# Keys spread over the blocks of a gathering stage, and a sine feed-forward layer joined with its LayerNorm

**Profile.** How to read it: one execution, slowest core, us unless ns; L and a number is a source line. 1 busy time by engine, 2 the same in 40 slices (tenths; PEclk the granted TensorE clock), 3 DMA queues, 4 the chain that set the end, 5 groups by cost and what they waited for, 6 DMA issues and landing times. The chain is left out here.

```text
span 1858.9 us, 28185 instructions
## 1 busy us (share of the span) xinstructions
PE 1270.5 (68%) x9836; PEld 864.4 (46%) x9836; DVE 1077.4 (58%) x2251; ACT 777.2 (42%) x1489; POOL 765.2 (41%) x978
## 2 busy tenths in 40 slices
PE   4560077999528997346999595799974137888848
PEld 4220044555427995244555264555554126545525
DVE  4679764999470111456998566488875666333223
ACT  2365026777514543245666563566651012222201
POOL 4200314666306553644555200466651002688730
PEclk9585588999758998667999698899995555999979
DMA  2000000000017882110000001000000031445431
GB/s 76 13 0 0 0 6 2 2 2 2 4 51 207 230 231 81 35 33 1 2 2 2 12 1 33 2 2 2 2 2 0 0 110 53 95 99 107 94 69 45
DMA packets 64198, 79.48 MB, mean 43 GB/s; under 512 B 8298, under 2 KB 45044, under 8 KB 63700
## 3 DMA queue, kind: packets, MB, share of 16 engines
q1 hardware_dynamic: 48276, 59.76, 10.4%
q0 software_dynamic: 15808, 18.24, 5.6%
HBM read 59.19 MB, written 18.78 MB: 42 GB/s over the span
## 5 line engine op out<-in xcount | busy, mean ns | idle before, releaser
L1818 PE MATMUL ps<-l3f_g_xgT,l3f_g_wu 128*128 128x512 f32 x256 | 120.3, 614 | 2.0 <-DVE l3f_g_h L1882 1.2
L1758 POOL DMA_INDIRECT l3f_sum_rows<-l3f_g_y,l3f_g_si x64 | 100.4, 1569 | 19.9 <-issue 19.9
L587 POOL TENSOR_TENSOR l3x_prob<-l3x_prob,l3x_rden 128x1232 f32<-128x1232 f32 x32 | 72.0, 2249 | 78.9 <-DVE l3x_rden L720 78.9
L681 ACT ACTIVATE l3x_pt<-ps 77x512 f32<-77x512 f32 x128 | 72.5, 591 | 71.9 <-PE ps L631 71.9
L587 POOL TENSOR_TENSOR l2x_prob<-l2x_prob,l2x_rden 128x1232 f32<-128x1232 f32 x32 | 72.0, 2249 | 71.8 <-DVE l2x_rden L720 71.8
L933 PE MATMUL ps<-l0f_gate,l0f_wT 128*128 x48 | 24.5, 665 | 109.0 <-DVE l0f_gate L852 108.9
L2033 DVE TENSOR_TENSOR l1f_g_y<-ps,l1f_g_wd 128x256 f32<-128x256 f32 x39 | 16.6, 425 | 141.0 <-PE ps L1989 134.4
L1882 DVE TENSOR_TENSOR l3f_g_h<-l3f_g_ga,ps 128x512 f32<-128x512 f32 x64 | 43.9, 688 | 93.8 <-ACT l3f_g_ga L1847 80.1
L587 POOL TENSOR_TENSOR l1x_prob<-l1x_prob,l1x_rden 128x1232 f32<-128x1232 f32 x32 | 72.0, 2249 | 57.7 <-DVE l1x_rden L720 57.7
L681 ACT ACTIVATE l2x_pt<-ps 77x512 f32<-77x512 f32 x128 | 72.6, 591 | 52.3 <-PE ps L631 52.3
L1847 ACT ACTIVATE l3f_g_ga<-ps 128x512 f32<-128x512 f32 x64 | 38.1, 597 | 133.2 <-PE ps L1818 106.3
(11 more groups left out here) (481 smaller groups left out, 3519.0 us busy)
## 6 DMA issues: line engine op xcount, KB each, us to landing
l1f_g_wd<-l1f_W SPq DMA_DIRECT2D x39, 322.0 KB
l1f_g_wu<-l1f_W SPq DMA_DIRECT2D x39, 256.0 KB
l3f_g_wu<-l3f_W SPq DMA_DIRECT2D x16, 512.0 KB
l1f_y_rows<-l1f_g_y SPq DMA_DIRECT2D x39, 128.0 KB
l3f_g_wd<-l3f_W SPq DMA_DIRECT2D x16, 256.0 KB
l3f_sum_rows<-l3f_slots_zero SPq DMA_DIRECT2D x1, 2304.0 KB, 9.6
l3f_rows<-l3f_route_own_rows SPq DMA_DIRECT2D x1, 2304.0 KB, 11.7
sb_x<-x SPq DMA_DIRECT2D x1, 2048.0 KB
```

Source lines behind the costliest of these rows:

```text
L587: pool.tensor_tensor(prob[n % 4][:], prob[n % 4][:], rden[n % 2][:].unsqueeze(2).broadcast_to([P, HEADS, KEYS]), ALU.mult).then_inc(normed, 1)
L681: sc.activation(pt[n % 2][:, r, :, :].rearrange("k h q -> k (h q)"), ps[0:KEYS, 6 + r % 2, :], ACT.Copy).then_inc(turned_kept, 1)
L1758: pool.indirect_dma_start(out=u["sum_rows"], out_offset=bass.IndirectOffsetOnAxis(ap=si[p][:, i:i + 1], axis=0), in_=y[p][:, i, :], in_off ...
L1818: ins = pe.matmul(bank(c, i), wu[p][:, (i * C + c) * P:(i * C + c + 1) * P], xgT[p][:], start=True, stop=True)
```

**Starting point.**

| what | us |
|---|---|
| time, median of 3 runs (lowest, highest) | 1870.94 (1869.83, 1872.65) |
| profiled execution, its own time | 1861.39 |
| span of the profiled execution | 1858.9 |
| gathering stage: first gather, last gather | 716.55, 822.0 |
| sine part: first instruction of its LayerNorm, first matmul of the layer, start of the last residual | 1026.71, 1053.47, 1143.62 |
| TensorE busy in 1065 to 1143 (its granted clock there) | 71.86 of 78 (1.00) |
| bias products, line 1032, in all | 15.5 |

**Task.**

```python
def _L2_xattn_ref(x, ctx, Wq, Wkv, Wproj, q_gamma, k_gamma):
    q = (x @ Wq).reshape(B, L, H, hd).transpose(0, 2, 1, 3)
    kv = (ctx @ Wkv).reshape(B, Lc, 2, H, hd).transpose(2, 0, 3, 1, 4)
    k, v = (kv[0], kv[1])
    q = _rmsnorm(q, q_gamma)          # over the 8 features of a head
    k = _rmsnorm(k, k_gamma)
    ...
def _L2_ffn_ref(x, W1, b1, quantum_phases, quantum_weights_real, quantum_weights_imag, W2, b2):
    def _quantum_transform(hidden, theta, w_real, w_imag):
        imag = w_imag * jnp.sin(theta + hidden * 0.1)
        quantum_phase = jnp.cos(theta) * w_real + jnp.sin(theta) * w_imag
        return hidden + quantum_phase * imag * 0.1
    hidden = jnp.einsum('bsd,df->bsf', x, W1) + b1          # 128 -> 512
    q = _quantum_transform(hidden, quantum_phases, quantum_weights_real, quantum_weights_imag)
    act = jax.nn.relu(q)
    return jnp.einsum('bsf,fd->bsd', act, W2) + b2
...
x = x + jnp.tanh(g_xattn[2]) * _L2_xattn_ref(_layernorm(x), ctx_1024, ...)
x = x + jnp.tanh(g_ffn[2]) * _L2_ffn_ref(_layernorm(x), ...)
```

**Patch.** In `combine_project` the key chunks and the sums of their squares go in three lots behind blocks -1 to 1 (`KEYS_AT`), their spreading and normalising behind blocks 3 to 5 (`SPREAD_AT`), their reciprocal into VectorE's block 2; TensorE takes the transposed query of the block before, then the block's own work, then the values of the next, and ScalarE's square moves into the next block. `layernorm`, `sine_constants` and `dense_ffn` of this layer become one function, `sine_ffn`: LayerNorm two blocks ahead in the same stage, GpSimd alone centring; one chunk of the up product and one tile of the down product in turn; the fraction and the gated bias (added to `x`) on GpSimd.

```diff
+    KEYS_AT = [(0, 3), (3, 5), (5, 7)] + [(0, 0)] * (NBLK - 2)
+    SPREAD_AT = [(0, 0)] * 4 + [(0, 3), (3, 5), (5, 7)] + [(0, 0)] * (NBLK - 6)
+    INVERT_AT = 2
...
@@ combine_project, tensor
-            for c in range(NK + 1):
-                if c < NK:
-                    key(c)
-                if c >= 1:
-                    key_sum(c - 1)
-            values(0)
-            for c in range(NK):
-                key_spread(c)
-            for b in range(NBLK):
-                turn(b)
-                if b >= 1:
-                    turn_query(b - 1)
+            for b in range(-1, NBLK):
+                if b >= 0:
+                    if b >= 1:
+                        turn_query(b - 1)
+                    turn(b)
+                    query(b)
+                for c in range(*KEYS_AT[b + 1]):
+                    key(c)
+                    key_sum(c)
+                for c in range(*SPREAD_AT[b + 1]):
+                    key_spread(c)
                 if b + 1 < NBLK:
                     values(b + 1)
-                query(b)
             turn_query(NBLK - 1)
@@ combine_project, scalar
+            for b in range(-1, NBLK):
+                if b >= 0:
+                    if b >= 1:
+                        square(b - 1)
+                    root(b)
+                    if b >= 1:
+                        root_query(b - 1)
+                    centre(b)
+                    if b >= 1:
+                        keep_query(b - 1)
+                    keep(b)
+                for c in range(*KEYS_AT[b + 1]):
+                    key(c)
+                    if c == NK - 1:
+                        sc.wait_ge(k_summed, NK)
+                        sc.activation(kroot[:], ps[:, 7, 0:KB], ACT.Sqrt, bias=t["eps"][:]).then_inc(k_rooted, 1)
                 if b + 1 < NBLK:
                     values(b + 1)
...
@@ combine_project, vector
             for b in range(NBLK):
                 add(b)
                 stats(b)
...
                 scales(b)
                 if b >= 1:
                     norm_query(b - 1)
+                if b == INVERT_AT:
+                    invert_keys()
+                for c in range(*SPREAD_AT[b + 1]):
+                    norm_keys(c)
...
+def sine_ffn(nc, t, d, stage, gate_at):
+    C = 4
+    K = NBLK * C
+    BACK = 7
...
+        @block.tensor
+            def up(k):
+                b, c = divmod(k, C)
+                if c == 0:
+                    pe.wait_ge(norm.kept, b + 1)
+                if k >= C:
+                    pe.wait_ge(combined, k - C + 1)
+                pe.matmul(ps[:, c, :], w[:, c * P:(c + 1) * P], t["xnT"][:, b * BLK:(b + 1) * BLK], start=True, stop=True).then_inc(made, 1)
+            def down(j):
+                b, i = divmod(j, TB)
+                if i == 0:
+                    pe.wait_ge(done, C * (b + 1))
+                    if b >= 2:
+                        pe.wait_ge(residual, b - 1)
+                for c in range(C):
+                    ins = pe.matmul(ps[:, 6 + b % 2, i * P:(i + 1) * P], h[b % 3][:, c, i * P:(i + 1) * P], w[:, (C + c) * P:(C + c + 1) * P],
+                                    start=(c == 0), stop=(c == C - 1))
+                if i == TB - 1:
+                    ins.then_inc(down_made, 1)
+            norm.turn(pe, 0)
+            norm.turn(pe, 1)
+            pe.wait_ge(loads, 48)
+            for k in range(K + BACK):
+                if k < K:
+                    up(k)
+                    if k % C == 1 and k // C + 2 < NBLK:
+                        norm.turn(pe, k // C + 2)
+                if k >= BACK:
+                    down(k - BACK)
...
+        @block.scalar
+            norm.root(sc, 0)
+            norm.root(sc, 1)
+            norm.keep(sc, 0)
+            norm.root(sc, 2)
+            norm.keep(sc, 1)
+            norm.root(sc, 3)
+            norm.root(sc, 4)
+            sc.wait_ge(angles, 1)
+            sc.activation(sc2[:], turns[:], ACT.Sin, scale=TWO_PI).then_inc(sines, 1)
+            sc.wait_ge(phase_ready, 1)
+            for k in range(K + 4):
+                if k >= 4:
+                    relu(k - 4)
+                if k < K:
+                    angle(k)
+                if 2 <= k < K + 2:
+                    sine(k - 2)
+                if k % C == 1 and k // C + 2 < NBLK and k < K:
+                    norm.keep(sc, k // C + 2)
...
+        @block.gpsimd
+            def bias(b):
+                xb = t["x"][:, b * BLK:(b + 1) * BLK].rearrange("p (n d) -> p n d", d=D)
+                pool.wait_ge(norm.normed["pool"], b + 1)
+                pool.tensor_tensor(xb, xb, gb[:].unsqueeze(1).broadcast_to([P, TB, D]), ALU.add).then_inc(biased, 1)
+            def fraction(k):
+                c = k % C
+                pool.wait_ge(rounded, k + 1)
+                pool.tensor_tensor(sn[c][:], ga[c][:], sn[c][:], ALU.subtract).then_inc(angled, 1)
+            norm.centre(pool, "pool", 0)
+            norm.centre(pool, "pool", 1)
+            pool.wait_ge(loads, 48)
+            pool.tensor_scalar(gb[:], b2[:], t["gate"][:, gate_at:gate_at + 1], None, ALU.mult).then_inc(gb_ready, 1)
+            pool.wait_ge(gb_ready, 1)
+            for k in range(K):
+                fraction(k)
+                b, c = divmod(k, C)
+                if c == 1:
+                    if b + 2 < NBLK:
+                        norm.centre(pool, "pool", b + 2)
+                if c == 3:
+                    bias(b)
...
+        @block.vector
+            norm.stats(v, 0)
+            norm.stats(v, 1)
+            norm.scales(v, 0)
+            norm.scales(v, 1)
+            constants_before()
+            for c in range(2, NCH):
+                norm.stats(v, c)
+                norm.scales(v, c)
+            for k in range(K + 2):
+                if k < K:
+                    round_(k)
+                if k == 2:
+                    constants_after()
+                if 2 <= k < K + 2:
+                    combine(k - 2)
+                if k >= BACK + TB and (k - BACK) % TB == 0:
+                    add((k - BACK) // TB - 1)
...
-            layernorm(nc, t, "ln5")
-            sine_constants(nc, t, d)
-            dense_ffn(nc, t, d, "l2f", 4, "sine", 6)
+            sine_ffn(nc, t, d, "l2f", 6)
```

More of the change, by code:

```diff
@@ L2201, in keep_query @@
                 sc.activation(t["xnT"][:, b * BLK:(b + 1) * BLK], ps[:, 4, :], ACT.Copy, scale=gamma_q).then_inc(q_kept, 1)
-            for c in range(NK):
-                key(c)
[L2205 to L2213, removed]
+            for b in range(-1, NBLK):
[14 more added lines that the diff above has]
+                        sc.activation(kroot[:], ps[:, 7, 0:KB], ACT.Sqrt, bias=t["eps"][:]).then_inc(k_rooted, 1)
                 if b + 1 < NBLK:
                     values(b + 1)
-                square(b)
-                if b >= 1:
-                    keep_query(b - 1)
+            square(NBLK - 1)
             root_query(NBLK - 1)
@@ L2261, in norm_query, with invert_keys, norm_keys @@
                                 qsum[:, at(b), :].rearrange("p n h -> p (n h)").unsqueeze(2).broadcast_to([P, TB * HEADS, HD]), ALU.mult).then_inc(q_normed, 1)
-            v.wait_ge(k_rooted, 1)
-            v.reciprocal(kroot[:], kroot[:]).then_inc(k_inverted, 1)
-            for c in range(NK):
+            def invert_keys():
+                v.wait_ge(k_rooted, 1)
+                v.reciprocal(kroot[:], kroot[:]).then_inc(k_inverted, 1)
+            def norm_keys(c):
                 v.wait_ge(k_spread, c + 1)
@@ L2277, in _, with sbs @@
                     norm_query(b - 1)
+                if b == INVERT_AT:
+                    invert_keys()
+                for c in range(*SPREAD_AT[b + 1]):
+                    norm_keys(c)
             sum_query(NBLK - 1)
             norm_query(NBLK - 1)
-def sine_constants(nc, t, d, C=4):
+def sine_ffn(nc, t, d, stage, gate_at):
+    C = 4
+    K = NBLK * C
+    BACK = 7
     with ExitStack() as ctx:
[L2285 to L2291, removed]
+        s = Sems(nc, ctx, stage)
+        norm = Norm(nc, ctx, t, stage, s, two_blocks(t["stage"]), ("pool", "pool", "pool", "pool"), bank=4)
+        loads, steps, phase_ready, angles, sines, amp_ready = (
+            s.one("loads"), s.one("steps"), s.one("phase_ready"), s.one("angles"), s.one("sines"), s.one("amp_ready"))
+        made, acted, rounded, angled, sined, combined, done = (
+            s.one(n) for n in ("made", "acted", "rounded", "angled", "sined", "combined", "done"))
+        down_made, residual, gb_ready, biased = s.one("down_made"), s.one("residual"), s.one("gb_ready"), s.one("biased")
+        ps = t["ps"]
+        def sbs(name, shape, n):
+            return [ctx.enter_context(nc.sbuf_tensor(f"{stage}_sb_{name}{p}", shape, F32)) for p in range(n)]
+        w = sbs("w", [P, 2 * C * P + C], 1)[0]
+        h, ga, sn = sbs("h", [P, C, BLK], 3), sbs("ga", [P, BLK], C), sbs("sn", [P, BLK], C)
+        b2, gb = sbs("b2", [P, D], 1)[0], sbs("gb", [P, D], 1)[0]
```

(76 more changed lines are left out.)

**Effect.** The changed kernel takes 1888.15 us (median of 10 runs, 1882.15 to 1891.39), the kernel before 1871.8 us beside it: 16.35 us more. Its profiled execution took 1889.13 us, with a span of 1886.5 us.

A forecast was written before the change was run, and what follows sets the result against it. The prediction took GpSimd to pace the gathering stage and TensorE to limit the sine stage. It summed -13 us for gathering and +4 us for the clock to -9 us, giving 1862 us, range 1846 to 1876.

The forecast's parts named there:

- The sine term: Joined sine stage: TensorE pauses about 4 us in six blocks, stage ends level at full clock, plus 4 us for lower clock.
- The gathering term: Gathering stage: additions first and keys spread over later blocks remove the 11.17 us ring wait; 13 us counted saved in all.
- The other ring stops: Gathering stage: GpSimd's later stops, 7.69 and 4.66 us, follow ScalarE stalls that the change does not remove; mostly kept.
- The other side: Both stages: TensorE near 0.8 clock costs 2 to 3 us a block, stalls eat gathering gain; about 1878 us; slower 0.24.

**Why the prediction was wrong.**

**The main cause.** The change was slower by 16.35 us because both of its stages lost. The joined sine stage alone took 9.3 us more than before and the new gathering stage alone 7.6 us more. In the sine stage the cause is shown: TensorE's transposes of a later block stood two chunks too early in its order, and with them moved two chunks later the kernel took 1853.71 us, 34 us less than with the change and 18.1 us less than before. In the gathering stage the loss is shown and its shares stay partly open.

**The sine term: the mechanism was right, its size was not.** I forecast that TensorE would stand about 4 us in each of six blocks for GpSimd's centring, and that the stage would end level with the old one plus 4 us for the clock. The five later pauses were 4.5 to 5.3 us, the fraction 1.27 us where I had estimated 1.1. Two sizes were off. The first pause was 12.8 us: the layer's first angle came 17.1 us into the stage (1053.64 after 1036.57), not 14, and TensorE, with the third block's transposes next in its order, could not use that time. And the clock cost more than 4 us: it was granted at 0.50 around each pause, in stretches of 6.8 us and of 13.65 us at the first, and TensorE's two products took 80.3 us of busy time where they took 70.4 us with the five later pauses cut to 1.3 to 1.4 us. The stage came to 130.4 us against 118.8, so +11.6 in the traces and +9.3 in the medians, where I had said +4. The Trainium skill, "TensorE: Matmul & The Clock Gate", section "What's actually happening", has a block that sets the clock by how busy the engine was; the traces agree, with 0.50 around each of these pauses and, in the kernel with the transposes moved, 1.00 from 1067.75 to 1136.02 us.

**The gathering term failed as a step: "each block has about 10 us of gathering to hide them".** Before, GpSimd stopped three times for a free buffer, 23.5 us in all; I counted 13 us of that as saved by spreading the keys over the blocks. Alone the stage cost 7.6 us, and with the whole change GpSimd stopped four times, 29.7 us in all. GpSimd's gathers do take about 10 us a block, but they do not hide work that stands in order ahead of the next block's chain. ScalarE did a lot of keys, then the values, then the square, and only then the next block's root; VectorE waited up to 6.0 us for the spreading and added nothing meanwhile. A key chunk took longer as well: with the clock at 0.50 the chunks were 2.45 us apart in front of the blocks (720.42 to 722.87 before) and 3.27 us apart between them (774.60 to 777.87 after), where TensorE sums the squares of a chunk before it makes the next one; before, the later chunks had the full clock and were 1.77 us apart. Keys in front cost 11.17 us of ring wait and not more than that, since the ring had meanwhile filled with two whole blocks, whose additions then began at 746.62 and 750.52 us.

The new order of a block (a block's query now ahead of the next block's values on TensorE, its square behind their copy on ScalarE), which I had given no price, took a share of its own. With the joined sine stage and the keys in front in both, the kernel was 9.3 us over before with the old order and 16.5 us over with the new one (1887.06 against 1870.6 us), and the stage took 130.6 and 135.6 us in the traces; the intervals of the two ratios overlap, so the share is likely and its size open. Spreading the keys on top took the stage to 140.7 us in the trace and made no difference in time that can be told from none. These are single traces, and TensorE's halts, told below, differ among them. With VectorE's normalising of the keys moved behind the next additions the stage stayed at 140.4 us.

**The other ring stops.** Before, the two later stops, 7.69 and 4.66 us, followed waits of ScalarE, and I kept most of them as stalls that the change does not remove. They did stay (waits of 16.46 and 7.58 us after the change), but they are not ScalarE's: in the semaphore records the signal of TensorE's key product, started at 739.36 us, came at 753.29 us. And the first stop, the 11.17 us that I had gone, came back as another behind these halts: 12.49 us with the change, 8.6 to 12.7 us in all four traces with spread keys.

**The other side.** The rival that I named, pauses that keep the clock near 0.8 and a gathering gain eaten by stalls, came nearest: the clock was 0.77 on average from 1054 to 1156 us. I gave it 1878 us and all slower outcomes together a chance of 0.24, and 1888.15 lies beyond the range's end of 1876 us. Its error was the sign of the gathering term: I let the gain be eaten, not turned into a loss.

**What to carry to other kernels.**

Before work for a later block is put into an engine's order, follow what it waits for: if its input comes from the chunk that the engine itself has just made, the engine waits for a whole round trip. Here a place two chunks later was worth 34 us. Work done all at once in front of a stage need not cost its whole length when a ring keeps filling meanwhile, and the same work spread out need not be free: price what it stands in front of on each engine, not the free time of the slowest engine. A pause of TensorE was paid twice here, once as idle time and once at the lower clock behind it, about 20 and 10 us.

**What the runs showed of the hardware that was not expected.**

TensorE's products were held up while gathers ran: with the change a key product recorded at 738.77 us released ScalarE at 753.31 us, 13 us late, and with VectorE's normalising moved ScalarE waited 14.07 us for a product of values. Such halts, profiled as released by "remote", stood in the gathering stage of every kernel traced, at places that moved with the order of the work, and in no other stage of the two main traces. They went together with GpSimd's stops: with the change its gathers paused for a free buffer at 757.9 us and the last late signal came at 761.7 us, before at 779.2 and 782.5 us, and in the other five traces the first long halt too ended 3 to 4 us behind such a pause. Taking the gathers away was not tried, so it is open whether they cause the halts, and how much of the ring's waits the halts cause.

VectorE's rounding of 128x512 took 0.42 us when GpSimd stood, as in the kernel before (a mean of 422 ns), and up to 1.4 us when it began while GpSimd worked; the mean rose to 693 ns:

```profile
1126.32 0.43 DVE L2457 TENSOR_SCALAR l2f_sb_sn<-l2f_sb_ga 128x512 f32<-128x512 f32 x1 [1.23 <-ACT l2f_sb_ga L2367]
...
1128.06 1.28 POOL L2406 TENSOR_TENSOR sb_x<-sb_x,l2f_sb_gb 128x512 f32<-128x512 f32 x1
...
1128.23 1.40 DVE L2457 TENSOR_SCALAR l2f_sb_sn<-l2f_sb_ga 128x512 f32<-128x512 f32 x1
```

In this timeline of the kernel after, the rounding that starts during GpSimd's bias ends with it, 0.3 us later. The Trainium skill, "SBUF — State Buffer", section "Who interferes with whom", says that such an operation of VectorE can need the pair of ports that it shares with GpSimd, and that whichever starts first then holds the pair while the other waits until it is done; these rows agree.

The last layer, the same code in all, took 294.7 to 309.3 us in seven traces: a difference of stages is safer to read than one of spans.
